# Token stage of a mixture-of-experts and attention block: two ScalarE steps placed ahead of the normalised rows, and a landing wait on GpSimd

## The chip, the cores and the metric

The kernel runs on one core of a Trainium2 chip. Times are device microseconds (us) of one execution, the median of several runs. A core has five engines, each with a queue of its own that runs in order: TensorE (PE, matmuls; PEld are its weight loads), VectorE (DVE), ScalarE (ACT), GpSimd (POOL) and SyncE (SP, which here issues most of the transfers). They meet only at semaphores.

## What is computed

Input: 8 x 1024 tokens of width 256. Three layers follow one another: a feed-forward layer, an attention layer and the same feed-forward layer again.

```python
def _L0_ffn_ref(x, router_w, router_bias, sw1, sw3, sw2, ew1, ew2):
    xf = x.reshape(-1, C)
    shared_out = jax.nn.silu(xf @ sw1) * (xf @ sw3) @ sw2
    s = jax.nn.sigmoid(xf @ router_w.T)
    _, topk_idx = jax.lax.top_k(s + router_bias, TOP_K)          # 2 of 8 experts
    s_sel = jnp.take_along_axis(s, topk_idx, axis=1)
    gates = s_sel / s_sel.sum(axis=1, keepdims=True)
    h = jax.nn.gelu(jnp.einsum('nd,edh->neh', xf, ew1), approximate=False)
    y = jnp.einsum('neh,ehd->ned', h, ew2)
    return shared_out + combination of y by the gates

x = x + 0.5 * ffn(layernorm(x))
x = x + attn(layernorm(x))     # spectra of q, k, v; running sum over tokens; inverse transform
x = x + 0.5 * ffn(layernorm(x))
```

## The kernel before

Both feed-forward layers have two stages. The **token stage** (`steps_a`) walks over 16 chunks (CH) of 512 tokens, each of J = 4 tiles of 128. For a chunk it makes the normalised rows, their transpose, the router's products and choice, the shared expert (hidden width 512 as M = 4 parts, then the down projection), and it scatters each row into the lists of its two experts in device memory. The **expert stage** (`phase_b`) then takes blocks of 256 rows from the lists. The attention stage lies between the two layers.

Products are made in three passes of a high and a low part (`three`, L723 to L725): ScalarE rounds a value to its high part, VectorE subtracts it to get the low part (`low`, L1007).

All engines run the same software pipeline, written out by hand, step s after step s: chunk s is finished while chunk s+1 is routed and chunk s+2 is normalised. `run_steps` unrolls by two and loops in between; in the loop, semaphore values are computed in registers. One step, engine by engine:

- TensorE (`step` of `steps_a`): router of s+1, hidden part 3 of s (`hidden(s, par, 3)`), router's transposes (L766), hidden parts 0 and 1 of s+1, ranks (`ranks`, L772 to L776, after VectorE's masks), `transposes` of s+2 (L748, wait for the rows, s_xn), first half of `down` of s (waits for the fourth low part, s_ul), hidden part 2 of s+1, second half of `down` of s. A hidden part waits until VectorE's product (L1136) has emptied its bank.
- ScalarE: high parts 0 and 1 of s (`high_u`, L508), sigmoid of part 2 (`sigmoid_gate`, L526), router's sigmoid (L544), high part 2, sigmoid of part 3, copy of the router's result (`prob`), then the rows of s+2 (L557), high part 3 of s, sigmoids of parts 0 and 1 of s+1, high part of the transposed rows.
- VectorE: low parts 0 and 1 of s, product of part 2 (`hidden`, L1134 and L1136), low part 2, product of part 3, `route` of s+1 (L1048 to the masks at L1073), low part 3 of s, product of part 0 of s+1, `places` of s+1 (ends with the slots, L1127, s_slot), product of part 1, low part of the transposed rows, gates, then for the next step shared output and statistics.
- GpSimd: rstd of s+3 (L401 to L407), then for s+1: row numbers (L428), a wait for the slots, four scatters (L439) with k = 0, a wait until they have landed (s_scat), number plus one (L435), four scatters with k = 1.

There are two buffers for rows, by the parity of the chunk. The rows of s+2 go where those of s were, so ScalarE waits at L557 until all eight scatters of s have landed.

Of the kernel before, what the change touches and what calls it, by code (L numbers as in the profile page):

```python
# [127 lines left out]
def inside(c, n):  # L128
    return not isinstance(c, int) or 0 <= c < n


def atleast(eng, sem, value):

    if not isinstance(value, int) or value > 0:
        eng.wait_ge(sem, value)


def build(nc, x, wq, wk, wv, rw, rb, sw1, sw3, sw2, ew1, ew2, c_main, c_fwd, c_inv, c_tok, c_fill, c_sign, out):
    ctx = ExitStack()
    with ctx:  # L140
# [3 lines left out]
        def sem(name):  # L144
            return ctx.enter_context(nc.semaphore(name))
# [106 lines left out]
        def apart(eng):  # L252


            eng.sem_inc(s_passed, 1)
# [18 lines left out]
        s_scat = [sem("scattered0"), sem("scattered1")]  # L274
# [119 lines left out]
        def _(pool):  # L394
            ch = Tally(pool, s_pool)

            def rstd_of(q, count, chunk=None):

                pool.wait_ge(s_var, count)
                apart(pool)  # L400
                ch.link(pool.tensor_scalar(rstd[:, q, :], mv[:, q, :, 1], LN_EPS, 1.0, ALU.add, ALU.mult))  # L401
                ch.link(pool.tensor_tensor(shift[:, q, :], mv[:, q, :, 0], neg_one[:], ALU.mult))
                ch.settle()
                ch.link(pool.tensor_tensor(rstd[:, q, :], rstd[:, q, :], half_neg[:, :], ALU.pow))
                ch.settle()
                if chunk is None:
                    pool.tensor_tensor(shift[:, q, :], shift[:, q, :], rstd[:, q, :], ALU.mult).then_inc(s_rstd, 1)  # L407
                else:
                    ch.link(pool.tensor_tensor(shift[:, q, :], shift[:, q, :], rstd[:, q, :], ALU.mult))
                    apart(pool)  # L410
                    ch.link(pool.tensor_scalar(plus_1[:, q, :], rstd[:, q, :], 1.0, 1.0, ALU.add, ALU.mult))
                    ch.settle()
                    apart(pool)
                    ch.link(pool.tensor_copy(rstd_1[:, bass.ds(chunk * J, J)], plus_1[:, q, :]))
                    pool.tensor_copy(shift_a[:, bass.ds(chunk * J, J)], shift[:, q, :]).then_inc(s_rstd, 1)

            def steps_a(layer):
                g0, v0 = CH * layer, 2 * CH * layer

                def step(s, par, half):  # L420
                    if inside(s + 3, CH):
                        rstd_of(1 - par, s + (v0 + 4))
                    if inside(s + 1, CH):
                        c, g, q = s + 1, s + (g0 + 1), 1 - par
                        number = rows[:, q, :, D:D + 1]
                        pool.wait_ge(s_xn, g + 1)
                        apart(pool)
                        ch.link(pool.tensor_copy(number, tok[:, bass.ds(c * J, J)].unsqueeze(2)))  # L428
                        pool.wait_ge(s_slot, g + 1)
                        for k in range(TOPK):  # L430
                            if k:
                                for h in range(2):
                                    pool.wait_ge(s_scat[h], g * 64 + 32)
                                apart(pool)
                                ch.link(pool.tensor_scalar(number, number, 1.0, 1.0, ALU.add, ALU.mult))  # L435
                            ch.settle()
                            apart(pool)
                            for j in range(J):
                                pool.indirect_dma_start(  # L439
                                    out=lists,  # L440
                                    out_offset=bass.IndirectOffsetOnAxis(ap=slots[:, q, k, j:j + 1], axis=0),
                                    in_=rows[:, q, j, :], in_offset=None).then_inc(s_scat[j // 2], 16)

                return step
# [61 lines left out]
        def _(act):  # L506
            def copy(o, i):
                return act.activation(o, i, ACT.Copy)  # L508
# [10 lines left out]
            def steps_a(layer):  # L519
                g0, v0 = CH * layer, 2 * CH * layer  # L520

                def sigmoid_gate(s, m):
                    n = s * M + (g0 * M + m)
                    act.wait_ge(s_hps, n + 1)
                    atleast(act, s_ul, n - 1)
                    act.activation(gate_u[:, m % 2, :], bank[:, 2 + 2 * (m % 2), :], ACT.Sigmoid).then_inc(s_sig, 1)  # L526

                def high_u(s, m):
                    n = s * M + (g0 * M + m)
                    act.wait_ge(s_u, n + 1)  # L530
                    if m == 0:
                        atleast(act, s_ops, s * 2 + 2 * g0)
                    copy(U["h"][:, m, :], gate_u[:, m % 2, :]).then_inc(s_uh, 1)

                def step(s, par, half):
                    now, nxt, far = inside(s, CH), inside(s + 1, CH), inside(s + 2, CH)
                    if now:
                        high_u(s, 0)
                        high_u(s, 1)
                        sigmoid_gate(s, 2)  # L540
                    if nxt:
                        act.wait_ge(s_rt, s + (g0 + 2))
                        atleast(act, s_logit, s + (g0 + 1))
                        act.activation(sig_t[:], bank[0:E, 6, :], ACT.Sigmoid).then_inc(s_rsig, 1)  # L544
                    if now:
                        high_u(s, 2)
                        sigmoid_gate(s, 3)
                    if nxt:
                        act.wait_ge(s_logit, s + (g0 + 2))
                        atleast(act, s_gated, s + (g0 + 1))  # L550
                        copy(prob[:].rearrange("p j e -> p (j e)"), bank[:, 7, 0:J * E]).then_inc(s_prob, 1)
                    if far:
                        act.wait_ge(s_rstd, s + (v0 + 3))
                        for h in range(2):
                            atleast(act, s_scat[h], s * 64 + 64 * (g0 + 1) if now else 64 * g0)
                        for j in range(J):
                            ins = act.activation(rows[:, par, j, 0:D],  # L557
                                                 X[:, bass.ds((s + 2) * J + j, 1), :].rearrange("p a d -> p (a d)"),
                                                 ACT.Identity, bias=shift[:, par, j:j + 1], scale=rstd[:, par, j:j + 1])
                        ins.then_inc(s_xn, 1)  # L560
                    if now:
                        high_u(s, 3)
                    if nxt:
                        sigmoid_gate(s + 1, 0)
                        sigmoid_gate(s + 1, 1)
                    if far:
                        act.wait_ge(s_tps, s + (g0 + 3))
                        copy(XT["h"][:, par, :, :], bank[:, 0:2, :]).then_inc(s_xh, 1)

                act.wait_ge(s_wlo, 4 + 3 * layer)  # L570
                act.wait_ge(s_elo, 8)
                return step
# [878 lines left out]
```

## Time and profile before

| | us |
|---|---|
| median of 3 runs | 1592.03 |
| lowest, highest | 1590.81, 1595.31 |
| the profiled execution | 1589.36 |
| its span, first to last instruction | 1587.5 |
| TensorE busy | 1427.9 (90%) |
| VectorE busy | 1270.1 (80%) |
| ScalarE busy | 930.5 (59%) |
| GpSimd busy | 786.1 (50%) |

By the times of its instructions, the token stage of the first layer lies from about 35 to 388 us, that of the second from about 960 to 1316 us. A share of busy time is a mean over stages with different limits, so each stage is read by itself: which engine stands still there, and what its wait ended with. Matmuls are pipelined, so the duration of one is longer than the distance to the next.

### The profile page before, as it was taken

What the parts mean: (1) busy time and instruction counts of PE and PEld (TensorE: products, weight loads), DVE (VectorE), ACT (ScalarE), POOL (GpSimd) and SP (SyncE); (2) the same over time, 40 slices, a digit from 0 to 9 for tenths busy, and PEclk for the clock granted to TensorE, in tenths of its full rate; (3) what the DMA queues carried; (4) which work ended last, traced back from release to release, by engine and by line L of the source; (5) the groups of instructions that cost most, each with busy time, mean ns of one, the idle gap of its engine ahead of it and who ended that gap; (6) DMA issues with size and microseconds to landing.
All of it is one profiled execution on the core that took longest, in us unless ns stands there. A gap on an engine that the chain in (4) does not pass through costs nothing. (4 is left out here: it accounts for less than half of the span.)

```text
span 1587.5 us, 34544 instructions
## 1 busy us (share of the span) xinstructions
PE 1427.9 (90%) x9656; PEld 1279.9 (81%) x9657; DVE 1270.1 (80%) x3425; ACT 930.5 (59%) x1435; POOL 786.1 (50%) x928
## 2 busy tenths in 40 slices
PE   0899999998999999899998878999999998999994
PEld 0677777776999999789998866887777787999994
DVE  4787888877789998478889976878788786799997
ACT  4344333332777776799998893334333335888783
POOL 0344544443576676543444433444454443776764
PEclk9999999999999999899999988999999998999998
DMA  8511111114567876100001010111111124688897
GB/s 289 168 48 53 55 51 48 51 44 134 150 208 233 233 230 195 60 1 1 0 1 52 27 40 24 46 51 46 55 55 48 48 91 138 182 253 273 266 277 236
DMA packets 108285, 177.01 MB, mean 112 GB/s; under 512 B 13937, under 2 KB 73209, under 8 KB 107897
## 3 DMA queue, kind: packets, MB, share of 16 engines
q1 hardware_dynamic: 82280, 104.16, 23.4%
q0 software_dynamic: 25920, 71.86, 12.1%
q8 instruction: 37, 0.61, 0.2%
q14 instruction: 48, 0.39, 0.1%
HBM read 95.75 MB, written 86.70 MB: 115 GB/s over the span
## 5 line engine op out<-in xcount | busy, mean ns | idle before, releaser
L451 POOL DMA_INDIRECT results<-b_yb,b_goal x284 | 329.8, 1161 | 184.0 <-issue 107.8
L439 POOL DMA_INDIRECT lists<-a_rows,a_slots x256 | 262.6, 1026 | 302.0 <-DVE a_slots L1127 213.3
L508 ACT ACTIVATE a_uh<-a_gate_u 128x512 fp32r<-128x512 f32 x128 | 76.9, 624 | 265.8 <-PE bank L725 222.5
L723 PE MATMUL bank<-b_xbth,b_w1h 128*128 128x256 f32 x568 | 171.5, 302 | 0.0
L723 PE MATMUL bank<-a_sw2h,a_uh 128*128 128x256 f32 x512 | 151.1, 295 | 15.9 <-DVE a_ul L1007 15.0
L725 PE MATMUL bank<-b_xbth,b_w1l 128*128 128x256 f32 x568 | 160.2, 282 | 0.0
L724 PE MATMUL bank<-b_xbtl,b_w1h 128*128 128x256 f32 x568 | 160.0, 282 | 0.0
L723 PE MATMUL bank<-ew_h,b_hth 128*128 x568 | 159.8, 281 | 0.0
L725 PE MATMUL bank<-ew_h,b_htl 128*128 x568 | 158.7, 279 | 0.0
L724 PE MATMUL bank<-ew_l,b_hth 128*128 x568 | 158.5, 279 | 0.0
L1007 DVE TENSOR_TENSOR a_ul<-a_gate_u,a_uh 128x512 fp32r<-128x512 f32 x128 | 85.4, 688 | 81.4 <-ACT a_uh L508 81.3
L724 PE MATMUL bank<-a_sw2l,a_uh 128*128 128x256 f32 x512 | 147.7, 289 | 0.0
L725 PE MATMUL bank<-a_sw2h,a_ul 128*128 128x256 f32 x512 | 147.4, 288 | 0.0
L1007 DVE TENSOR_TENSOR b_htl<-b_hb,b_hth 128x512 fp32r<-128x512 f32 x142 | 97.2, 684 | 41.7 <-ACT b_hth L508 41.2
L557 ACT ACTIVATE a_rows<-X,shift,rstd 128x256 f32 (+1 forms) x128 | 66.4, 590 | 107.3 <-DMA lists<-a_rows,a_slots 99.5
L508 ACT ACTIVATE b_xbth<-bank 128x512 fp32r<-128x512 f32 x142 | 84.8, 597 | 75.7 <-PE bank L873 74.5
L723 PE MATMUL bank<-t_wfh,t_xah 128*128 128x256 f32 x384 | 114.5, 298 | 12.8 <-DVE t_xal L1007 9.8
L1288 DVE SCALAR_TENSOR_TENSOR X<-b_yt,gates,X 128x256 f32 (+1 forms) x224 | 107.3, 481 | 17.9 <-DMA b_yt<-results 6.0
L723 PEld LDWEIGHTS bank<-a_sw2h,a_uh 128*128 128x128 f32 x512 | 101.0, 197 | 23.5 <-DVE a_ul L1007 22.2
L470 POOL TENSOR_TENSOR t_sq<-t_sq 128x508 f32<-128x508 f32 x32 | 46.2, 1443 | 142.9 <-ACT t_sq L642 112.8
L526 ACT ACTIVATE a_gate_u<-bank 128x512 f32<-128x512 f32 x128 | 75.5, 590 | 68.0 <-DVE a_ul L1007 54.5
L723 PE MATMUL bank<-a_xth,a_sw1h 128*128 128x512 f32 x256 | 105.4, 412 | 5.9 <-DVE a_gate_u L1136 5.0
(214 smaller groups left out, 4690.2 us busy)
## 6 DMA issues: line engine op xcount, KB each, us to landing
b_xb<-lists SPq DMA_DIRECT2D x142, 264.0 KB
b_yt<-results SPq DMA_DIRECT2D x112, 256.0 KB
X<-in_L_attn_x SPq DMA_DIRECT2D x16, 512.0 KB, 4.6
out<-X SPq DMA_DIRECT2D x16, 512.0 KB
results<-b_yb,b_goal POOLq DMA_INDIRECT x284
lists<-in_c_fill SPq DMA_DIRECT2D x16, 264.0 KB, 3.8
w_raw_ew<-in_L_ffn_ew SPq DMA_DIRECT2D x2, 2048.0 KB, 13.9
lists<-a_rows,a_slots POOLq DMA_INDIRECT x256, 2.4
```

Of the source, the lines that this page charges most:

```text
L439: pool.indirect_dma_start(out=lists, out_offset=bass.IndirectOffsetOnAxis(ap=slots[:, q, k, j:j + 1], axis=0), in_=rows[:, q, j, :], in_of ...
L451: pool.indirect_dma_start(out=results, out_offset=bass.IndirectOffsetOnAxis(ap=goal[:, u, blk:blk + 1], axis=0), in_=YB[:, u % 4, blk, :], ...
L470: return pool.tensor_tensor(part[:, :, 1:NF], part[:, :, 1:NF], part[:, :, NF + 1:], ALU.add)
L508: return act.activation(o, i, ACT.Copy)
L526: act.activation(gate_u[:, m % 2, :], bank[:, 2 + 2 * (m % 2), :], ACT.Sigmoid).then_inc(s_sig, 1)
L557: ins = act.activation(rows[:, par, j, 0:D], X[:, bass.ds((s + 2) * J + j, 1), :].rearrange("p a d -> p (a d)"), ACT.Identity, bias=shift[ ...
L723: pe.matmul(o, a("h"), b("h"), start=first, stop=False)
L724: pe.matmul(o, a("h"), b("l"), start=False, stop=False)
L725: return pe.matmul(o, a("l"), b("h"), start=False, stop=last)
L1007: return dve.tensor_tensor(o, v, h.bitcast(F32), ALU.subtract)
L1288: ins = dve.scalar_tensor_tensor(xt, YT[slot][:, k * D:(k + 1) * D], gates[:, k, bass.ds(t, 1)], xt, ALU.mult, ALU.add)
```

## The change

On ScalarE, in each step of the token stage, the fourth high part of chunk s and the first sigmoid of chunk s+1 are issued before the wait for the buffer and the rows of chunk s+2. The second sigmoid stays behind the rows. On GpSimd, the wait on the scatters' semaphores, which stood only ahead of the second four scatters (k = 1), now also stands ahead of the first four, for the value that all scatters of the chunk before give. Until now that was implied: the slots of s+1 came after the first sigmoid of s+1, and that came after ScalarE's wait.

```diff
@@ GpSimd, steps_a
                         pool.wait_ge(s_slot, g + 1)
                         for k in range(TOPK):
+                            for h in range(2):
+                                atleast(pool, s_scat[h], g * 64 + 32 * k)
                             if k:
-                                for h in range(2):
-                                    pool.wait_ge(s_scat[h], g * 64 + 32)
                                 apart(pool)
                                 ch.link(pool.tensor_scalar(number, number, 1.0, 1.0, ALU.add, ALU.mult))
                             ch.settle()
@@ ScalarE, steps_a
                         copy(prob[:].rearrange("p j e -> p (j e)"), bank[:, 7, 0:J * E]).then_inc(s_prob, 1)
+                    if now:
+                        high_u(s, 3)
+                    if nxt:
+                        sigmoid_gate(s + 1, 0)
                     if far:
                         act.wait_ge(s_rstd, s + (v0 + 3))
                         for h in range(2):
@@
                         ins.then_inc(s_xn, 1)
-                    if now:
-                        high_u(s, 3)
                     if nxt:
-                        sigmoid_gate(s + 1, 0)
                         sigmoid_gate(s + 1, 1)
```

## Rows read from the trace of the kernel before

**Rows 1.** The page, busy time, share of the span and instructions of an engine.

```profile
PE 1427.9 (90%) x9656; PEld 1279.9 (81%) x9657; DVE 1270.1 (80%) x3425; ACT 930.5 (59%) x1435; POOL 786.1 (50%) x928
```

**Rows 2.** Busy time by stretches: token stage of either layer, expert stage in between.

```profile
80.00:360.00 280.00, 263.50 (x1533) 215.50 (x1532) 222.82 (x783) 104.91 (x197) 132.18 (x178) 1.00 0.14 50
...
1000.00:1300.00 300.00, 283.52 (x1643) 232.78 (x1643) 240.38 (x846) 110.41 (x206) 141.94 (x188) 0.99 0.14 51
...
450.00:500.00 50.00, 50.00 (x429) 50.00 (x429) 44.79 (x98) 36.70 (x61) 34.79 (x31) 1.00 0.78 235
```

**Rows 3.** TensorE's waits (total us, times, longest), 80 to 360; first row of 1000 to 1300.

```profile
PE bank L748 <- ACT a_rows L557: 12.7, 12, 1.5
PE bank L723 <- DVE a_gate_u L1136: 2.0, 4, 0.5
PE bank L723 <- DVE a_ul L1007: 0.9, 6, 0.2
...
PE bank L748 <- ACT a_rows L557: 12.5, 12, 1.5
```

**Rows 4.** Timeline of ScalarE: start, us, engine, line, operation, [idle before, releaser].

```profile
218.01 2.07 ACT L557 ACTIVATE a_rows<-X,shift,rstd 128x256 f32 x4 [3.89 <-DMA lists<-a_rows,a_slots]
219.99 0.61 ACT L508 ACTIVATE a_uh<-a_gate_u 128x512 fp32r<-128x512 f32 x1
220.51 0.57 ACT L526 ACTIVATE a_gate_u<-bank 128x512 f32<-128x512 f32 x1
...
239.24 2.08 ACT L557 ACTIVATE a_rows<-X,shift,rstd 128x256 f32 x4 [2.93 <-DMA lists<-a_rows,a_slots]
```

**Rows 5.** Timeline of TensorE: transposes of rows, router products, a hidden part's last matmul.

```profile
69.72 1.87 PE L748 MATMUL bank<-cst,a_rows 128*128 128x128 f32 x8 [2.57 <-ACT a_rows L557]
...
208.22 0.40 PE L723 MATMUL bank<-a_xth,rwh 128*8 128x512 f32 x1
...
215.61 0.39 PE L725 MATMUL bank<-a_xth,a_sw3l 128*128 128x512 f32 x1
...
220.14 1.09 PE L748 MATMUL bank<-cst,a_rows 128*128 128x128 f32 x8 [1.34 <-ACT a_rows L557]
...
229.98 0.40 PE L723 MATMUL bank<-a_xth,rwh 128*8 128x512 f32 x1
...
337.69 0.40 PE L723 MATMUL bank<-a_xth,rwh 128*8 128x512 f32 x1
```

**Rows 6.** Timeline of VectorE in the same steps: slots, fourth product, low part, slots.

```profile
202.21 0.17 DVE L1127 CAST a_slots<-a_small 128x8 int32<-128x8 f32 x1
...
214.91 0.69 DVE L1136 TENSOR_TENSOR a_gate_u<-a_gate_u,bank 128x512 f32<-128x512 f32 x1
...
220.64 0.69 DVE L1007 TENSOR_TENSOR a_ul<-a_gate_u,a_uh 128x512 fp32r<-128x512 f32 x1 [2.37 <-ACT a_uh L508]
...
223.98 0.17 DVE L1127 CAST a_slots<-a_small 128x8 int32<-128x8 f32 x1
```

**Rows 7.** Timeline of GpSimd: scatters and the counting instruction.

```profile
210.83 1.39 POOL L439 DMA_INDIRECT lists<-a_rows,a_slots  x1 [0.82 <-POOL a_rows L435]
...
228.98 0.96 POOL L439 DMA_INDIRECT lists<-a_rows,a_slots  x1 [0.30 <-DMA lists<-a_rows,a_slots]
231.59 0.20 POOL L435 TENSOR_SCALAR a_rows<-a_rows 128x4 f32<-128x4 f32 x1 [1.65 <-issue]
```

**Rows 8.** The page, DMA issues: count and median us from issue to landing.

```profile
lists<-a_rows,a_slots POOLq DMA_INDIRECT x256, 2.4
```

**Rows 9.** Timeline of VectorE in a later step: fourth product, masks.

```profile
343.40 0.69 DVE L1136 TENSOR_TENSOR a_gate_u<-a_gate_u,bank 128x512 f32<-128x512 f32 x1
...
346.62 0.22 DVE L1073 TENSOR_TENSOR_SCAN a_inc_b<-cst,a_small 128x32 bf16<-128x32 f32 x1
```

## The prediction

> **What bounds the kernel now.** I read the table of busy shares first: TensorE is busy 1427.9 us, 90% of the span [rows 1], the highest share of all. So an edit pays only where TensorE stands still. The change touches the token stage alone, so the next view is the table by stretches, for one long regular piece of it in each layer: 263.5 of 280 us and 283.5 of 300 us busy, at a granted clock of 1.00 and 0.99, that is 2.4 GHz [rows 2]. What is left is 16.5 us in each. The list of waits for the same stretches names nearly all of it [rows 3]: 12.7 and 12.5 us in 12 waits each of the transposes (L748) for ScalarE's normalised rows (L557), 2.0 us of the first hidden product for VectorE's product (L1136), 0.9 us of the down projection for the fourth low part (L1007); these last two rows read the same in both stretches and stand once. That is 15.6 and 15.4 us, **31.0 us** together, and it is all this change can win from TensorE in the regular part.
>
> Then one step in order of time. I measure from R, the start of the router products of the next chunk on TensorE. With R = 208.22: the last matmul of the next chunk's first hidden product starts at R+7.39 and, with its 0.39, ends at R+7.78; the transposes start at 220.14, R+11.92, after 1.34 us of idle time, so TensorE was done with what stands ahead of them at 218.80, R+10.58 [rows 5]. The next R is 229.98, 21.76 us on. Taken off 1.34 and one wait of 0.15 (0.9 us in 6 [rows 3]) TensorE's own work is **20.27 us a step**.
>
> Why rows are late: ScalarE idles 3.89 us in front of them, until the scatters of the chunk that had this buffer have landed [rows 4]. They run from 218.01 to 220.08, and TensorE starts 0.06 us later. Only then come the fourth high part (219.99) and 0.52 us later the first sigmoid [rows 4]. VectorE, which has finished the masks, idles 2.37 us for that high part, and the slots of the next chunk are ready at 223.98 + 0.17 = 224.15 [rows 6]. GpSimd scatters only with slots. This closes a loop: landing, rows, high part and sigmoid, VectorE, slots, scatters, next landing. From slots to the next rows it takes 224.15 to 239.24 = 15.09 us in one step, 202.38 to 218.01 = 15.63 in the other [rows 4, 6]. The two alternate; the second has scatters of 1.39 us among those of 0.96 [rows 7]. The period, 21.76 and 21.23 us by turns, is this loop's and not TensorE's.
>
> **The change part by part.**
>
> *High part and first sigmoid ahead of the rows.* Nothing is added to ScalarE: one copy and one sigmoid, about 0.52 us from one start to the next each, change places with four row instructions of 2.07 us. In their new place they lie in the 3.89 us idle, if what they need is there. The high part needs VectorE's product of the fourth part, the sigmoid needs the hidden product, R+7.78. The cleanest row for VectorE without this stall's after-effects is one near the end of the stage, in which it runs well ahead: R = 337.69 there [rows 5], the product ends 343.40 + 0.69 = R+6.40, the masks 346.62 + 0.22 = R+9.15 [rows 9]. So the high part runs at about R+6.45, the sigmoid at R+7.82, and the rows can start at R+8.33, end at R+10.40, and let the transposes go at R+10.46. TensorE is not ready for them before R+10.58. Cover: 0.12 us, which is thin; every tenth beyond it costs a tenth per step.
>
> *What VectorE gains.* It no longer waits 2.37 us for the high part: it goes on at R+9.15. From the start of its low part to the finished slots it took 220.64 to 224.15 = 3.51 us [rows 6], so the slots are ready at R+12.65 instead of 224.15 - 208.22 = R+15.93, 3.3 us earlier. Its sigmoid is there (R+8.4), the rank products too (R+10.58).
>
> *Does the landing still hold the rows?* Slots R+12.65, plus 15.09 to 15.63, plus whatever the added waits cost, minus the new period 20.27: the next rows could start at R+7.5 to R+8.0 of the next step. ScalarE is free for them at R+8.33. So the landing is no longer last, by 0.3 us in the worse of the two steps; ScalarE's order is, and behind that TensorE itself. The loop alone, once round two steps, gives 2T = 12.65 + 15.63 + 2.13 (rows and start) + 9.69 (transposes to the R after, 20.27 - 10.58) = 40.1, T = 20.05 us, under 20.27.
>
> *GpSimd waits itself for the last landing.* Two waits with a computed value stand in front of the first scatter of each chunk, behind its wait for the slots. Queued behind them on GpSimd are this chunk's eight scatters and the next chunk's rstd; ScalarE's rows and with them the transposes wait for those. What they wait for has landed by about R+8, 4.6 us before the slots. So only the instructions cost. No row prices such a pair alone. Lower bound 0 (two waits more remove no work, so no gain); upper bound 0.8 us, as the whole idle time between the counting instruction and the first scatter behind it is 0.82 us, with a wait and all else that is in it (210.83 [rows 7]). I take 0.15: today's pair of landing waits ends 231.59 - 228.98 = 2.61 us after the start of the last scatter ahead of it, and of that the scatter's landing takes 2.4 by the median [rows 7, 8], so 0.2 is left for the pair and what stands beside it. This uses half of the 0.3 us; at 0.8 the rows start 0.5 us late and cost TensorE 0.3 to 0.4 us a step.
>
> *What else could be next.* VectorE's work in a step: of the 21.76 us at least 2.37 go [rows 6], which leaves 19.4, 0.9 under 20.27. So the waits for L1136 (4.0 us) should go with its lateness, and the 0.15s for the low part too, as it is then ready 1.6 us before the transposes end. The clock: with TensorE busy 50.00 of 50 us in the expert stage it was granted 1.00 [rows 2], so a fuller token stage should not lower it.
>
> *The first steps.* The wait of 2.57 us before the transposes at 69.72 [rows 5] is for the first landing of all, which nothing here hastens; it stays. In the step before, rows now stand behind a sigmoid that waits for TensorE; they end as the transposes are due: 0 to 0.1 us. The end of the stage has no rows, and there the order is the old one.
>
> **The sum.** 31.0 us of waits, 24 steps that waited for rows. I leave 2 us: 0.05 to 0.1 us a step for the thin cover and the GpSimd waits. Gain 29 us. The profiled execution took 1589.36 us (span 1587.5 and 1.9 around it), so 1560.4; the median of the runs, 1592.03, is 2.7 us above it: **1563 us**.
>
> **Rivals.**
>
> *The landing still sets the pace.* The scatters move against VectorE's work: the second four start at about R+0.8 to 1.2 and meet the low parts. If two more of them take 1.39 instead of 0.96, the counting instruction is slowed by half a microsecond and the waits cost 0.5, the way from slots to rows is 17.5 us; 2T = 41.97, T = 20.98: 0.55 us instead of 1.29 a step over 24 steps, a gain of some 14 us, **1578**. For it: the long scatters exist in every second step. Against: in the step of 15.63 two such scatters are already in, and two more have no row.
>
> *All scatters are slowed, no gain.* Eight at 1.39 instead of 0.96 are 3.4 us on 15.09: 18.5, T = 21.5, what it is today: **1591**. The step of 15.63 us lost only 0.54 us in all. The Trainium skill, SBUF — State Buffer, "Who interferes with whom", says that a VectorE instruction with two SBUF inputs contends with a GpSimd instruction that reads SBUF, and whoever comes first blocks the other for its whole duration. Had each scatter met such a block, this rival's time would come out; the trace agrees with it only in part, as the scatter at 228.98 stayed at 0.96 us.
>
> *Rows held back by the sigmoid: slower.* The rows can no longer go before the hidden product and the fourth product are through. They end 0.05 + 0.52 + 0.50 + 2.07 = 3.14 us after VectorE's fourth product, and TensorE idles as soon as that ends later than R+7.4. Today it is R+7.38 in late steps (215.60 [rows 6]), R+6.40 in early ones. It is a loss from R+8.7 on, where the new idle passes the 1.29 us of now; at R+9.5 it is 2.1 us, 0.8 more in 24 steps, **1612**. For it: the cover is 0.12 us. Against: VectorE would have to be 1.3 us later than in the latest step shown, while 2.4 us of its idle time go.
>
> *It doesn't do what it says.* If the sigmoid's hidden product or the low part before it were late, the moved pair would stall ahead of the rows; both are dated above, R+7.78 and long before. This is in the two cases before.
>
> **Chances.** Forecast (TensorE paces the step, 1556 to 1568): 0.66. Landing still sets it (1568 to 1586): 0.19. No change, within 0.3% (4.8 us, about what a measurement of this kernel can tell from none): 0.10. Slower: 0.05. Range 1556 to 1580: the low end is 1589.4 - 31 = 1558 with 2 us for the first steps and the spread of runs, the high end takes in the landing rival's 1578. Faster 0.85, same 0.10, slower 0.05.
>
> **What would show it.** Right: router starts 20.3 us apart; the waits of L748 for L557 in the two stretches under 3 us together; ScalarE's rows starting right behind the sigmoid at R+8.3; VectorE's wait for the fourth high part gone, slots at R+12.6; L1136 and L1007 waits of TensorE gone; TensorE busy 98 to 99% of the stretch. Wrong: a ScalarE wait in front of the rows that is still for the landing (then the landing sets the pace), scatters of 1.4 us in numbers, or L748's waits back with ScalarE waiting for VectorE's fourth product.

## The result, and the profile after

| | before | after |
|---|---|---|
| median of the runs, us | 1592.44 (8 runs) | 1551.96 (8 runs) |
| lowest to highest, us | 1588.47 to 1596.48 | 1548.31 to 1553.17 |
| profiled execution, us | 1589.36 | 1551.73 |
| its span, us | 1587.5 | 1549.9 |

The ratio is 0.9741, with a 95% interval of 0.9726 to 0.9756. The kernel is faster by 40.5 us by the medians and by 37.6 us by the profiled executions. 29 us were forecast (1563.0, range 1556 to 1580), so the sign is right, and the time lies 4 us below the low end. The forecast missed the median by 11.0 us. Between the profiled executions it was 1560.4 (1563.0 less the 2.7 added for the median), and 1551.73 was measured: 8.7 us of the miss are the kernel's. The other 2.4 are chance: the median lay 2.7 us above the profiled execution before, and lies 0.2 above it after.

The page's busy line of after, which answers to [rows 1]:

```profile
PE 1416.3 (91%) x9656; PEld 1277.1 (82%) x9657; DVE 1271.0 (82%) x3425; ACT 938.2 (61%) x1435; POOL 780.9 (50%) x928
```

The number of TensorE instructions is the same, yet its busy time fell by 11.6 us. The rest of the span, in which it idles, fell from 1587.5 - 1427.9 = 159.6 to 1549.9 - 1416.3 = 133.6 us, by 26.0. Together that is the whole 37.6. The 11.6 us are the first sign of what went wrong in the prediction: waits had been hidden inside "busy".

Busy time of the engines for 80 to 360 us of after, as in [rows 2], and below it, in a second fence, TensorE's waits for 80 to 340 (one row) and for 975 to 1260 us (two rows), the regular part of either token stage, as in [rows 3]:

```profile
80.00:360.00 280.00, 279.24 (x1655) 232.77 (x1654) 239.03 (x846) 113.12 (x205) 137.67 (x187) 1.00 0.16 56
```

```profile
PE bank L749 <- ACT a_rows L561: 0.7, 1, 0.7
...
PE bank L749 <- ACT a_rows L561: 2.1, 3, 0.8
PE bank L724 <- DVE a_gate_u L1137: 0.5, 1, 0.5
```

TensorE is now busy for 279.24 of 280 us at the same granted clock of 1.00; 12 waits of 12.7 us for the rows have become one of 0.7, and in the second layer 12.5 us have become 2.1. The waits for the low part are gone. (A line number of a TensorE or VectorE helper is one higher than before; L749 is L748 of before.)

One regular step, R = 202.59. First ScalarE, as in [rows 4], and one step of the odd kind from earlier in the stage (111.64):

```profile
111.64 2.08 ACT L561 ACTIVATE a_rows<-X,shift,rstd 128x256 f32 x4 [0.55 <-DMA lists<-a_rows,a_slots]
...
209.07 0.63 ACT L508 ACTIVATE a_uh<-a_gate_u 128x512 fp32r<-128x512 f32 x1 [1.45 <-DVE a_gate_u L1137]
210.34 0.60 ACT L526 ACTIVATE a_gate_u<-bank 128x512 f32<-128x512 f32 x1 [0.64 <-PE bank L726]
210.83 2.07 ACT L561 ACTIVATE a_rows<-X,shift,rstd 128x256 f32 x4
```

TensorE, as in [rows 5]: router starts, and the transposes and the first matmul of the down projection between them:

```profile
202.59 0.40 PE L724 MATMUL bank<-a_xth,rwh 128*8 128x512 f32 x1
...
212.95 1.09 PE L749 MATMUL bank<-cst,a_rows 128*128 128x128 f32 x8
213.80 0.36 PE L724 MATMUL bank<-a_sw2h,a_uh 128*128 128x256 f32 x1
...
222.37 0.40 PE L724 MATMUL bank<-a_xth,rwh 128*8 128x512 f32 x1
...
242.24 0.40 PE L724 MATMUL bank<-a_xth,rwh 128*8 128x512 f32 x1
```

VectorE, as in [rows 6], and GpSimd, as in [rows 7]:

```profile
211.55 0.23 DVE L1074 TENSOR_TENSOR_SCAN a_inc_b<-cst,a_small 128x32 bf16<-128x32 f32 x1
211.69 0.67 DVE L1008 TENSOR_TENSOR a_ul<-a_gate_u,a_uh 128x512 fp32r<-128x512 f32 x1
...
215.00 0.17 DVE L1128 CAST a_slots<-a_small 128x8 int32<-128x8 f32 x1
```

```profile
203.94 1.12 POOL L439 DMA_INDIRECT lists<-a_rows,a_slots  x1 [0.82 <-POOL a_rows L435]
...
207.90 0.96 POOL L439 DMA_INDIRECT lists<-a_rows,a_slots  x1 [0.30 <-issue]
...
216.22 1.09 POOL L439 DMA_INDIRECT lists<-a_rows,a_slots  x1 [5.18 <-issue]
```

Steps are 19.78 and 19.87 us long by turns (222.37 - 202.59, 242.24 - 222.37), where they were 21.76 and 21.24. ScalarE waits for nothing in front of the rows. VectorE goes from the masks to the fourth low part without the wait of 2.37 us, and the slots are ready at 215.17, R+12.58.

Where the 37.6 us lie, by landmarks on TensorE's timeline (starts of router products; a token stage ends where the first product of the expert stage starts):

| stretch | before | after | difference |
|---|---|---|---|
| layer 0: first two steps | 39.85 to 80.70 | 39.98 to 83.05 | +2.2 |
| its next 12 steps | to 337.69 = 256.99 | to 321.54 = 238.49 | -18.5 |
| rest of its token stage | to 394.79 | to 378.34 | -0.3 |
| expert stage, attention | to 965.33 | to 947.58 | -1.3 |
| layer 1: first two steps | to 1008.08 = 42.75 | to 990.08 = 42.50 | -0.2 |
| its next 12 steps | to 1266.41 = 258.33 | to 1230.09 = 240.01 | -18.3 |
| rest of its token stage | to 1324.93 = 58.52 | to 1286.63 = 56.54 | -2.0 |
| the rest | to 1587.5 | to 1549.9 | +0.7 |

With the 0.1 us of the later start these add up to the 37.6. The two regular parts hold 36.8 us of it. The 2.2 us lost in the first two steps are not the change's: the first of them takes 13.38 us in the profile of before and 15.54 in that of after, but also 15.58 in that of the kernel e1_wait_only, which has ScalarE's order of before. Its products are 0.23 us apart from 43.99 on in the shorter form (before), and 0.43 us apart until 47.97 in the longer one (after); why is not shown. The profiled execution of before had the shorter form; part of the difference between 37.6 and 40.5 may be this.

### The profile page after: what moved, and what is told of

It is laid out like the page before. It is cut to its first block and busy times, and to the rows that moved or that the text cites. A ratio compares the mean times of both kernels' runs of the same rounds, so it can differ in the third digit from the quotient of the medians.

```text
span 1549.9 us, 34595 instructions
## 1 busy us (share of the span) xinstructions
PE 1416.3 (91%) x9656; PEld 1277.1 (82%) x9657; DVE 1271.0 (82%) x3425; ACT 938.2 (61%) x1435; POOL 780.9 (50%) x928
## 3 DMA queue, kind: packets, MB, share of 16 engines
q0 software_dynamic: 25920, 71.86, 12.5%
## 5 line engine op out<-in xcount | busy, mean ns | idle before, releaser
L439 POOL DMA_INDIRECT lists<-a_rows,a_slots x256 | 257.6, 1006 | 267.3 <-issue 165.2
L1008 DVE TENSOR_TENSOR b_htl<-b_hb,b_hth 128x512 fp32r<-128x512 f32 x142 | 97.4, 686 | 42.7 <-ACT b_hth L508 42.5
L725 PE MATMUL bank<-t_wfl,t_xah 128*128 128x256 f32 x384 | 109.7, 286 | 0.0
L725 PEld LDWEIGHTS bank<-b_xbtl,b_w1h 128*128 128x128 f32 x568 | 108.2, 190 | 0.0
L724 PEld LDWEIGHTS bank<-b_xbth,b_w1h 128*128 128x128 f32 x568 | 107.8, 190 | 0.1
```

What stands on the lines that cost most here:

```text
L439: pool.indirect_dma_start(out=lists, out_offset=bass.IndirectOffsetOnAxis(ap=slots[:, q, k, j:j + 1], axis=0), in_=rows[:, q, j, :], in_of ...
L724: pe.matmul(o, a("h"), b("h"), start=first, stop=False)
L725: pe.matmul(o, a("h"), b("l"), start=False, stop=False)
L1008: return dve.tensor_tensor(o, v, h.bitcast(F32), ALU.subtract)
```

## The experiments

Nine runs, one of them of the kernel after again. Ratios are to the kernel before, run on the same chip.

**The GpSimd waits alone (e1_wait_only).** The kernel before with

```diff
                         for k in range(TOPK):
+                            for h in range(2):
+                                atleast(pool, s_scat[h], g * 64 + 32 * k)
                             if k:
-                                for h in range(2):
-                                    pool.wait_ge(s_scat[h], g * 64 + 32)
```

> The kernel before with GpSimd's landing wait in front of the first four scatters added and nothing moved on ScalarE. Theory A (a loop paces the old kernel: landing, rows, fourth high part, first sigmoid, VectorE, slots, scatters, landing): the pair of waits lies in the loop and costs what the changed kernel shows between slots and first scatter, 1.05 instead of 0.90 us, so the period grows by 0.15 us: 24 steps, about 4 us, 1596 us. Theory B (the waits are met and cost nothing, or TensorE paces the step): 1592 us, period unchanged. A much dearer wait (0.8 us) would give 1611.

Measured: 1593.09 us, ratio 0.9998 (0.9986 to 1.0009). The lines of GpSimd, the first scatter of the second four and the first of the next chunk:

```profile
213.66 1.28 POOL L439 DMA_INDIRECT lists<-a_rows,a_slots  x1 [0.82 <-POOL a_rows L435]
...
227.92 1.09 POOL L439 DMA_INDIRECT lists<-a_rows,a_slots  x1 [6.63 <-issue]
```

The slots end at 226.87, so the first scatter starts 1.05 us behind them, where it was 225.05 - 224.15 = 0.90: the pair costs the 0.15 us that were forecast. But the steps are only about 0.05 us longer (21.84 to 21.86 and 21.23 to 21.24 by turns, once the first steps are over; mean 21.55 against 21.50). From slots to the next rows it takes 15.68 and 15.13 us, 0.05 and 0.04 more than before, as the slow scatter of 1.39 us took 1.28 in its new place: 0.11 of the 0.15 came back there. The added waits cost nothing that can be measured, by a coincidence of place and not because they are free.

**The high part alone (e2_high_only).** The kernel after, with the first sigmoid behind the rows again:

```diff
                         high_u(s, 3)
-                    if nxt:
-                        sigmoid_gate(s + 1, 0)
                     if far:
...
                     if nxt:
+                        sigmoid_gate(s + 1, 0)
                         sigmoid_gate(s + 1, 1)
```

> The changed kernel with the first sigmoid put back behind the rows; only the fourth high part stays ahead of them. Theory A (loop): from the start of the rows to the slots it takes 5.5 us instead of 6.1, as only the sigmoid is left behind the rows; with 15.4 from slots to landing and 0.15 for the waits the period is 21.0 us, a quarter to a third of the change's gain, about 1580 us. ScalarE waits for the landing again. The low part is ready before the transposes, so if the down projection starts 0.84 us after the transposes and not 1.17 to 1.24, that part of a step was the wait for the low part. Theory R (TensorE's transposes and what follows are slower after any stall): 1.17 to 1.24 stays, as there is still a stall. Theory S (the two moves add up independently, each half of the gain): 1572 us.

Measured: 1577.96 us, ratio 0.9903 (0.9886 to 0.9919). ScalarE's rows, and the transposes of the first of these two steps on TensorE:

```profile
216.32 2.07 ACT L559 ACTIVATE a_rows<-X,shift,rstd 128x256 f32 x4 [1.75 <-DMA lists<-a_rows,a_slots]
...
236.96 2.08 ACT L559 ACTIVATE a_rows<-X,shift,rstd 128x256 f32 x4 [0.78 <-DMA lists<-a_rows,a_slots]
```

```profile
218.44 1.09 PE L748 MATMUL bank<-cst,a_rows 128*128 128x128 f32 x8 [1.24 <-ACT a_rows L559]
```

The landing still holds the rows. The steps are 21.08 and 20.72 us, and from the rows' start to the slots' end it takes 5.5 us instead of 224.15 - 218.01 = 6.14, since VectorE's next product still waits for the sigmoid behind the rows. Theory R of the expectation, that TensorE works more slowly behind a stall, does not hold: after 1.24 us of idle time the down projection starts 0.85 us behind the transposes (1.24 in the kernel before, where it waits for the low part; 0.83 in e8_after_one_row, where nothing waits). This half brings about 15 of the 40 us (0.0097 of 1593).

**The sigmoid alone (e3_sigmoid_only).** The kernel after, with the fourth high part behind the rows again:

```diff
-                    if now:
-                        high_u(s, 3)
                     if nxt:
                         sigmoid_gate(s + 1, 0)
                     if far:
...
+                    if now:
+                        high_u(s, 3)
                     if nxt:
                         sigmoid_gate(s + 1, 1)
```

> The changed kernel with the fourth high part put back behind the rows; only the first sigmoid stays ahead. Theory A (loop): VectorE's low part stands ahead of the first product in its queue and waits for the high part, so the slots come 6.1 us after the start of the rows as before; with the waits the period is 21.65 us, 1592 to 1596 us: no gain at all. Theory S (each move gives half): 1572 us.

Measured: 1597.56 us, ratio 1.0022 (1.0011 to 1.0033). ScalarE's rows, and VectorE's low part:

```profile
218.60 2.07 ACT L559 ACTIVATE a_rows<-X,shift,rstd 128x256 f32 x4 [1.34 <-DMA lists<-a_rows,a_slots]
```

```profile
221.22 0.69 DVE L1008 TENSOR_TENSOR a_ul<-a_gate_u,a_uh 128x512 fp32r<-128x512 f32 x1 [2.37 <-ACT a_uh L508]
```

The sigmoid is early, and nobody can use it: on VectorE's queue the low part stands ahead of the product that needs the sigmoid, and it waits its 2.37 us as before. So one half of the change alone gives about 15 us, the other costs 2 to 5 (the interval), and both together give 40: the loop is opened only when nothing that the slots need is behind the rows. What exactly costs those few us is not shown: the regular steps of the profiled execution, a low one of 1592.45 us, are as long as those of e1_wait_only (21.84 and 21.25 us), and the expectation ended at 1596.

**The kernel after again (a0_after),** unchanged, for comparison on the chip of the next three.

> The changed kernel itself, on the chip of the three runs beside it. Both theories: 0.974 of the kernel before, as measured, about 1552 us; steps of 19.79 and 19.87 us by turns.

Measured: 1549.89 us (1543.87 to 1552.12), ratio 0.973 (0.9706 to 0.9754), steps of 19.78 and 19.84 us. It repeats.

**Rows in halves (e4_rows_in_halves).** The kernel after, each row instruction cut in two:

```diff
+                        W = D // 2
                         for j in range(J):
-                            ins = act.activation(rows[:, par, j, 0:D],
...
+                            for w in range(0, D, W):
+                                ins = act.activation(rows[:, par, j, w:w + W],
...
```

> The changed kernel with each row instruction of ScalarE cut in two of half the width, so that the rows take longer by d (the fixed part of four instructions, 0.5 to 1.2 us, to be read from the trace) and nothing else moves. Theory M: rows are last in the changed kernel, so each step grows by all of d: 24 times d, 1564 to 1580 us; the idle row of TensorE shows 0.15 to 0.25 us less than the distance from the rank products to the transposes has grown, and the down projection stays 0.84 us behind the transposes. Theory F (my forecast: 0.12 us of cover, TensorE's own work): growth of d less 0.1, and the idle row shows the whole wait. Theory R (a stall slows what follows): the distance to the down projection grows to 1.17 or more.

Measured: 1582.62 us, ratio 0.9945 (0.9927 to 0.9963), 32.7 us above a0_after. ScalarE's rows, and TensorE between two router starts:

```profile
199.99 3.18 ACT L563 ACTIVATE a_rows<-X,shift,rstd 128x128 f32 x8
```

```profile
191.76 0.40 PE L727 MATMUL bank<-a_xth,rwh 128*8 128x512 f32 x1
...
203.31 1.09 PE L752 MATMUL bank<-cst,a_rows 128*128 128x128 f32 x8 [1.13 <-ACT a_rows L563]
...
212.72 0.40 PE L727 MATMUL bank<-a_xth,rwh 128*8 128x512 f32 x1
```

The rows are 3.18 - 2.07 = 1.11 us longer, and so is the step, 20.96 us. The cover of 0.12 us that the prediction gave the rows doesn't exist: each tenth costs a tenth. (32.7 / 1.11 is 29 steps rather than 24, since the first and last steps of each stage pay as well.) The idle row also shows its error here. The transposes start at R+11.55, where without a wait they start at R+10.29 (below): the true wait is 1.26 us, and the row says 1.13. Behind the transposes the down projection starts 0.84 us later here too, so the stall slows nothing that follows.

**Later scatters (e6_pool_later).** The kernel after, with five small copies more on GpSimd between its wait for the slots and the first scatter:

```diff
                         pool.wait_ge(s_slot, g + 1)
+                        for _ in range(5):
+                            ch.settle()
+                            apart(pool)
+                            ch.link(pool.tensor_copy(number, tok[:, bass.ds(c * J, J)].unsqueeze(2)))
...
```

(Left out: the number of counted GpSimd instructions in a turn, 10 in the calls of `run_steps`, becomes 20.)

> The changed kernel with five more copies of the row numbers on GpSimd between its wait for the slots and the first scatter, some 1.5 us in all. Theory A (loop with a margin of 0.3 us in the changed kernel): the landing is last again, ScalarE waits for it in front of the rows, and twice the period is 12.6 + 15.2 + 1.5 + 2.1 + 9.4 = 40.8, so 20.4 us instead of 19.83: 14 us more, about 1566 us. Theory B (the landing has more room than the 1.5): 1552 us and no such wait.

Measured: 1572.15 us, ratio 0.9875 (0.9854 to 0.9896). ScalarE's rows:

```profile
200.16 2.08 ACT L565 ACTIVATE a_rows<-X,shift,rstd 128x256 f32 x4 [0.52 <-DMA lists<-a_rows,a_slots]
...
220.70 1.59 ACT L565 ACTIVATE a_rows<-X,shift,rstd 128x256 f32 x3 [0.57 <-DMA lists<-a_rows,a_slots]
```

With the scatters about 1.8 us later the wait for the landing is back, and the steps are 20.46 to 20.56 us, near the 20.4 expected: about 0.7 longer for 1.8. The way round through TensorE takes two steps, which share the delay; twice 0.7 is 1.4, so some 0.4 us of the 1.8 was room. The total lies 6 us above the 1566 expected, partly by a few long steps early in each stage, one of which is shown in the last section. So in the kernel after the landing is hidden, but not by much.

**Transposes in two halves (e7_split_transposes).** The kernel after, in which TensorE transposes the first two tiles of rows before it waits for the other two:

```diff
+        s_xa = sem("xn_half")
...
+                            if j == J // 2 - 1:
+                                ins.then_inc(s_xa, 1)
                         ins.then_inc(s_xn, 1)
@@ TensorE, transposes
-                    pe.wait_ge(s_xn, g + 1)
+                    pe.wait_ge(s_xa, g + 1)
...
-                    for k in range(KD):
-                        for j in range(J):
-                            ins = pe.transpose(bank[:, k, j * P:(j + 1) * P], rows[:, par, j, k * P:(k + 1) * P], ident)
+                    for k, j in [(k, j) for h in range(2) for k in range(KD) for j in (2 * h, 2 * h + 1)]:
+                        if (k, j) == (0, J // 2):
+                            pe.wait_ge(s_xn, g + 1)
+                        ins = pe.transpose(bank[:, k, j * P:(j + 1) * P], rows[:, par, j, k * P:(k + 1) * P], ident)
```

> The changed kernel with a semaphore more: ScalarE reports the first two rows by themselves, and TensorE transposes them before it waits for the other two. Theory M: TensorE's own work is 19.69 us a step (the step of the changed kernel that starts at 83.05 has no wait), and the 0.10 and 0.18 us above it in the other steps are still the wait for the rows, which no idle row shows. Then the steps go to 19.7 us, 0.14 us in 24 steps, 3 us, 1549 us. Theory N (TensorE already paces the step and the difference is scatter of its own): no change, or 1 us slower for the wait more.

Measured: 1546.80 us (1546.60 to 1548.09), ratio 0.972 (0.9702 to 0.9738). TensorE's router starts and the transposes:

```profile
200.29 0.40 PE L727 MATMUL bank<-a_xth,rwh 128*8 128x512 f32 x1
...
210.58 1.07 PE L753 MATMUL bank<-cst,a_rows 128*128 128x128 f32 x8
...
219.98 0.40 PE L727 MATMUL bank<-a_xth,rwh 128*8 128x512 f32 x1
```

The step is 19.69 us in nine of the twelve regular steps of the first layer (within 0.05); in the other three, of 20.0 us, rows wait about 0.5 us for the landing. So the rows were last in the kernel after, by 0.1 to 0.2 us, and in the nine they no longer are. Its median is 3 us under that of a0_after; the intervals overlap, so only the trace settles that it is faster.

**One instruction for the rows, in the kernel after (e8_after_one_row) and in the kernel before (e9_before_one_row).** The same edit in both. It leaves out the normalisation of three tiles in four (all take the shift and rstd of the first), so tokens may be routed otherwise, and the argument goes by the steps and not by the total:

```diff
-                        for j in range(J):
-                            ins = act.activation(rows[:, par, j, 0:D],
-                                                 X[:, bass.ds((s + 2) * J + j, 1), :].rearrange("p a d -> p (a d)"),
-                                                 ACT.Identity, bias=shift[:, par, j:j + 1], scale=rstd[:, par, j:j + 1])
+                        ins = act.activation(rows[:, par, 0:J, 0:D], X[:, bass.ds((s + 2) * J, J), :],
+                                             ACT.Identity, bias=shift[:, par, 0:1], scale=rstd[:, par, 0:1])
```

> The kernel after, with the four row instructions of ScalarE (2.07 us together) replaced by one over all four tiles; it uses the shift and rstd of the first tile for all, so the normalisation of three tiles in four is left out. One 128x1024 instruction should take about 1.1 us by the 0.61 of the 128x512 copies, so the rows end about 1.0 us earlier in each step. Theory A (TensorE's own work is 19.69 us a step, and the rows are last by 0.1 to 0.2 us in the kernel after): the steps fall from 19.79/19.86 to 19.6 to 19.7 us and no further, a gain of 2 to 4 us over about 24 steps, 1546 to 1548 us, and TensorE waits no more for the rows in the regular steps. Theory B (TensorE's own work is 20.27 us as the idle rows were read, and only faster matmuls by chance gave 19.8): nothing moves, 1550 us. Theory C (the loop over slots, scatters and landing still sets the pace): it is shortened by the whole 1.0 us, steps of 18.8 to 18.9 us, 1526 us.

> The kernel before, with the four row instructions of ScalarE replaced by one over all four tiles (shift and rstd of the first tile for all; the normalisation of three tiles in four is left out), about 1.0 us shorter; the order of the work is that of before. Theory A (in the kernel before the pace is set by the loop landing, rows, high part and sigmoid, slots, scatters, next landing, which is gone round once in each step: 15.09 or 15.63 from slots to rows and about 6.1 from rows to slots): every step is shorter by the whole 1.0 us, 20.2 and 20.8 by turns instead of 21.24 and 21.76, ScalarE still waits for the landing ahead of the rows, 24 to 28 us gained, 1564 to 1568 us. Theory B (the rows delay only TensorE's transposes; the loop doesn't hold them): the steps keep their length, 1592 us.

Measured: e8_after_one_row 1544.33 us, ratio 0.9687 (0.967 to 0.9703). Its stretch 80 to 340 us, one wait of ScalarE, and two router starts:

```profile
80.00:340.00 260.00, 260.00 (x1549) 216.67 (x1549) 223.97 (x780) 99.03 (x159) 132.44 (x177) 1.00 0.15 54
```

```profile
208.96 1.24 ACT L560 ACTIVATE a_rows<-X,shift,rstd 128x1024 f32 x1 [0.54 <-DMA lists<-a_rows,a_slots]
```

```profile
200.06 0.40 PE L722 MATMUL bank<-a_xth,rwh 128*8 128x512 f32 x1
...
219.75 0.40 PE L722 MATMUL bank<-a_xth,rwh 128*8 128x512 f32 x1
```

The one instruction takes 1.24 us, 0.83 less than the four. All 12 regular steps of the first layer are 19.69 us to 0.05, and TensorE is busy for 260.00 of 260 us. The rows of a step that waits for no landing end 0.83 us earlier, and those that wait for it, as the one at 208.96, still end before TensorE is ready for them (R+10.14 against R+10.29). The step gets only 0.1 to 0.2 shorter: **19.69 us is TensorE's own work**, not 20.27. The span fell by 4.8 us against after, a little over the 2 to 4 expected: the odd steps of 20.5 us (below) are gone too. VectorE is no rival for the pace, with 223.97 us of work in these 260.

e9_before_one_row took 1571.69 us, ratio 0.9856 (0.984 to 0.9873). Its rows on ScalarE:

```profile
195.49 1.24 ACT L556 ACTIVATE a_rows<-X,shift,rstd 128x1024 f32 x1 [2.94 <-DMA lists<-a_rows,a_slots]
...
216.44 1.24 ACT L556 ACTIVATE a_rows<-X,shift,rstd 128x1024 f32 x1 [3.91 <-DMA lists<-a_rows,a_slots]
...
236.85 1.24 ACT L556 ACTIVATE a_rows<-X,shift,rstd 128x1024 f32 x1 [2.95 <-DMA lists<-a_rows,a_slots]
```

ScalarE stands still ahead of them as long as before (3.91 and 2.95; 3.89 and 2.93 in [rows 4]), yet they come 20.95 and 20.41 us apart instead of 21.76 and 21.23: each step is shorter by the 0.83 (1.0 was expected, and so 1564 to 1568 us for the whole). If the landing came at a time of its own, shorter rows would have brought nothing. So the landing waits for the rows as the rows wait for the landing, once in each step: the loop that the prediction read is there, and it set the pace.

## Why the prediction was right, and where it was wrong

**What bounds the kernel before, and the loop: right.** e9_before_one_row shows the loop, and e2_high_only and e3_sigmoid_only show that it goes through both moved instructions. The stretches that were read hold the gain.

**The dates of a step: right within 0.1 us on ScalarE and VectorE.** Forecast and measured (R = 202.59): high part R+6.45 and R+6.48; sigmoid R+7.82 and R+7.75; rows' start R+8.33 and R+8.24, end R+10.40 and R+10.31; transposes R+10.46 and R+10.36; slots' end R+12.65 and R+12.58. The wait of 2.57 us in the second step stayed, at 2.60.

**The GpSimd waits: right in size** (0.15 us, e1_wait_only), and with no loss in the end. The forecast allowed 0 to 0.8, so that it hit 0.15 is partly luck. Expecting 4 us of loss from them in that run was a miss, since it took the scatters' own times as fixed.

**The landing: right, but for four steps.** The last scatter starts at 207.90; with the 2.4 us of [rows 8] it has landed at 210.3. Where rows waited for it, as in the kernel before, they started about 0.2 us behind such a landing, so here they could have started at 210.5. They start at 210.83: 0.3 us of room, as forecast (an estimate by the median landing). e6_pool_later, with 1.8 us of delay, brings the wait back. In one regular step of the first layer and three of the second the landing rival did come true. It is the row at 111.64 above: 0.55 us of waiting, a step of 20.54 us, because two of the second four scatters took 1.46 and 1.31 us.

**TensorE's own work of 20.27 us a step, and with it "31.0 us" as all that the change can win: wrong.** This is the step that failed: TensorE's own work is 19.69 us, and the regular part gave 36.8 us. The low end of the range was worked out from the same 31 and fails with it. The 20.27 was worked out as 21.76 - 1.34 - 0.15, with the idle rows taken for the whole of the waits. The same profile of before held the answer, in the first of the 12 regular steps, in which the rows came in time (in the second layer one such step took 19.92 us):

```profile
80.70 0.40 PE L723 MATMUL bank<-a_xth,rwh 128*8 128x512 f32 x1
...
90.93 0.17 PE L776 MATMUL bank<-a_inc_b,ones_b 128*128 128x8 bf16 x1
90.95 1.07 PE L748 MATMUL bank<-cst,a_rows 128*128 128x128 f32 x8
...
100.52 0.40 PE L723 MATMUL bank<-a_xth,rwh 128*8 128x512 f32 x1
...
218.63 0.17 PE L776 MATMUL bank<-a_inc_b,ones_b 128*128 128x8 bf16 x1
220.14 1.09 PE L748 MATMUL bank<-cst,a_rows 128*128 128x128 f32 x8 [1.34 <-ACT a_rows L557]
221.38 0.38 PE L723 MATMUL bank<-a_sw2h,a_uh 128*128 128x256 f32 x1 [0.15 <-DVE a_ul L1007]
```

That step took 100.52 - 80.70 = 19.82 us, of which 0.15 was still a wait for the low part. Without a wait the transposes start 0.02 us after the last rank product started; in the late step it is 1.51. The wait was 1.49 us and the row says 1.34, because it counts only from the end of the last record, 0.17 us after its start, while the next matmul could have started at once. So it goes wherever a wait follows pipelined matmuls:

| wait in the step R = 208.22 | by start to start | by its row |
|---|---|---|
| transposes for the rows | 1.51 - 0.02 = 1.49 | 1.34 |
| down projection for the low part | 1.24 - 0.83 = 0.41 | 0.15 |
| first hidden product for VectorE's | 0.47 - 0.34 = 0.13 | no row |
| together | 2.03 | 1.49 |

(0.83 and 0.34 are the distances in e8_after_one_row, where nothing waits.) 21.76 - 2.03 is 19.73, against 19.69 measured; 0.04 is spread over the rest. The prediction subtracted 1.49 and was 0.58 us a step too high. What the rows leave out stands in TensorE's busy time, as records that lie over a wait; over 24 such steps it would be, by this estimate, 24 x (2.03 - 1.49) = 13 us, against the 11.6 us by which the busy time fell.

**The cover of 0.12 us: wrong, and in the same way.** It compared the rows with R+10.58, the end of the record of the last product ahead of the transposes. TensorE could go on at R+10.25 to R+10.29. So the rows are last by some 0.1 to 0.2 us in every step, as e7_split_transposes and e4_rows_in_halves show. By these numbers the sum comes out: the 24 regular steps had a mean of (256.99 + 258.33) / 24 = 21.47 us and now have 19.82 (19.78 and 19.87 by turns), 24 x 1.65 = 39.6 us; less the four odd steps, each some 0.7 us longer, that is the 36.8 us measured.

**The rivals.** Rows held back by the sigmoid did not come: VectorE's fourth product ends at R+6.45, and it was to be a loss only from R+8.7. That all scatters are slowed did not come either. The Trainium skill, SBUF — State Buffer, "Who interferes with whom", has it that a VectorE instruction with two SBUF inputs and a GpSimd instruction that reads SBUF contend, and whoever comes first blocks the other. The trace agrees for one direction, and more closely than the prediction allowed (last section): each scatter is held by itself, by where it starts. The scatter at 228.98, which the prediction counted against the rule, started during no low part. In the other direction nothing is seen: a low part that starts within a scatter is no longer than others (235.77 in the kernel before, 0.39 us after the start of a scatter: 0.70 us).

## What to carry to other kernels

Read TensorE's own work in a loop from start to start, in a step in which nothing is late, and date its readiness by the start of the instruction ahead and not by the end of its record; the sum of idle rows is a lower bound of what can be won, here 31 of 37 us. Where an engine waits ahead of an instruction, ask whether what it waits for waits in turn for something queued behind that instruction: then it is a loop, and all that the way round needs has to be moved in front, as one of the two here gave 15 of the 40 us and the other a small loss. When such a loop is opened, look for what is last by a tenth (here the rows, which a finer wait takes away for another 3 us).

## What the runs showed of the hardware

**A scatter that starts during a low part waits until it ends.** VectorE's low parts (L1008, two inputs in SBUF) in the odd step of after and in the regular one:

```profile
103.67 1.28 DVE L1008 TENSOR_TENSOR a_ul<-a_gate_u,a_uh 128x512 fp32r<-128x512 f32 x2
...
107.19 0.69 DVE L1008 TENSOR_TENSOR a_ul<-a_gate_u,a_uh 128x512 fp32r<-128x512 f32 x1 [0.70 <-ACT a_uh L508]
...
203.51 1.28 DVE L1008 TENSOR_TENSOR a_ul<-a_gate_u,a_uh 128x512 fp32r<-128x512 f32 x2
```

and scatters of the same step:

```profile
104.37 1.46 POOL L439 DMA_INDIRECT lists<-a_rows,a_slots  x1 [0.82 <-POOL a_rows L435]
106.13 0.96 POOL L439 DMA_INDIRECT lists<-a_rows,a_slots  x1 [0.30 <-issue]
107.40 1.31 POOL L439 DMA_INDIRECT lists<-a_rows,a_slots  x1 [0.30 <-issue]
```

The scatter at 104.37 starts when the second low part (103.67 + 0.64 = 104.31, to 104.95) has 0.58 us to go, and is 0.50 longer than 0.96; that at 107.40 has 0.48 us to wait and is 0.35 longer; that at 203.94 starts with 0.2 us of the first low part to go and is 0.16 longer. The scatter at 106.13 meets only a product with its second input in PSUM, and takes 0.96. In the regular stretches (80 to 340 and 1000 to 1260 us) 31 scatters of the kernel after and 37 of that before start inside a low part of the shared expert; the time above 0.96 us is what is left of the low part, less 0.04 to 0.15, and no scatter outside is longer by more than 0.13. Which scatters are slow is so a matter of tenths in the order of two queues, which explains how 0.15 us of waits could come down to 0.05 a step in e1_wait_only.

**The clock after a wait.** In e6_pool_later one early step took 23.24 us (127.11 to 150.35). The transposes in it, on TensorE, and the stretch behind them:

```profile
139.44 1.09 PE L753 MATMUL bank<-cst,a_rows 128*128 128x128 f32 x8 [1.91 <-ACT a_rows L565]
```

```profile
140.00:144.00 4.00, 4.00 (x23) 4.00 (x22) 3.51 (x11) 1.02 (x1) 2.20 (x7) 0.57 0.00 1
```

After a wait of 1.91 us the granted clock was 0.57 over 4 us, near the lower of its two levels, and the first half of the down projection took 4.45 us from its start to the next hidden product, instead of 2.95. The steps behind it did not make up for it (19.86, 21.08 and then 20.5 us). Most waits of 1.3 to 1.5 us in the kernels before and e4_rows_in_halves had 1.00 behind them, but not all. The kernel before has one case in the second layer:

```profile
1040.97 1.09 PE L748 MATMUL bank<-cst,a_rows 128*128 128x128 f32 x8 [1.51 <-ACT a_rows L557]
```

Over the 4 us from there the granted clock was 0.71, and the step took 23.19 us. It cost next to nothing, as the next one took 19.92: together 43.11 us, where two steps usually take 43.13, since the loop and not TensorE set the pace. The length of the wait alone does not decide: e6_pool_later has a wait of 2.10 us at 1019.33 with 1.00 over the 4 us from its end, e3_sigmoid_only one of 2.39 us at 1064.97 with 1.00, and e2_high_only one of 2.10 us at 1056.26 with 0.62. So a wait may cost more than its length, and which waits do is left open by these runs.
